# Conv-attention, Mamba and expert hybrid: four key tiles' softmax denominators on TensorE, and one expert bias product per four chunks

## The edit

For a batch's last query tile (t = 7), key tiles 28 to 31 are no longer added by GpSimd and the DMA; `values` multiplies their probabilities by ones right behind their value products and accumulates in PSUM bank 7. The counts of the semaphores are adapted. In the experts, one bias product of 512 columns at the first chunk of a group replaces four of 128 columns.

```diff
+LAST_PE = [28, 29, 30, 31]
...
-        NPOOL, NDMA = len(POOL_TILES), len(DMA_TILES)
+        LPOOL, LDMA = len([k for k in POOL_TILES if k not in LAST_PE]), len([k for k in DMA_TILES if k not in LAST_PE])
+        NPOOL, NDMA = len(POOL_TILES) * (NQ - 1) + LPOOL, len(DMA_TILES) * (NQ - 1) + LDMA
...
+        def tiles_of(kind, t):
+            return kind if t < NQ - 1 else [k for k in kind if k not in LAST_PE]
...
                     for h in range(HEADS):
                         i = mm(PS[DH * h:DH * h + DH, 6, :], XT[:, kt, DH * h:DH * h + DH],
                                PR[:, slot, h, :], start=(kt == 0), stop=(kt == NK - 1))
+                    if t == NQ - 1 and kt in LAST_PE:
+                        pe.wait_ge(x1_done, g)
+                        for h in range(HEADS):
+                            i = mm(PS[DH * h:DH * h + DH, 7, :], ONES[:, 0:DH], PR[:, slot, h, :],
+                                   start=(kt == LAST_PE[0]), stop=False)
                     i.then_inc(pv_done, 1)
...
                     for h in range(HEADS):
-                        mm(PS[DH * h:DH * h + DH, 7, :], ONES[:, 0:DH], ACCD[t % 2][:, h, :], start=True, stop=False)
-                    pe.wait_ge(pool_added, (b * NQ + t + 1) * NPOOL + 1)
+                        mm(PS[DH * h:DH * h + DH, 7, :], ONES[:, 0:DH], ACCD[t % 2][:, h, :], start=(t < NQ - 1), stop=False)
+                    pe.wait_ge(pool_added, pool_count(b, t) + len(tiles_of(POOL_TILES, t)) + 1)
...
                         if g >= 2:
                             pe.wait_ge(x_final, b * NG + g - 1)
-                    mm(PS[:, 4 + g % 2, 128 * n:128 * n + 128], Be[:, :], GTS[g % 2][0:NE, 128 * n:128 * n + 128], start=True, stop=False)
+                        mm(PS[:, 4 + g % 2, :], Be[:, :], GTS[g % 2][0:NE, :], start=True, stop=False, skip_group_check=True)
                     pe.wait_ge(e3_mixed, (b * NK + c + 1) * 3)
...
-                        if kt in DMA_TILES:
+                        if kt in tiles_of(DMA_TILES, t):
...
-                        elif kt in POOL_TILES:
+                        elif kt in tiles_of(POOL_TILES, t):
```

More of the change, by code:

```diff
@@ L347, in hybrid_kernel, with pool_count, dma_count @@
         N_LOADS = 19
-        NPOOL, NDMA = len(POOL_TILES), len(DMA_TILES)
+        LPOOL, LDMA = len([k for k in POOL_TILES if k not in LAST_PE]), len([k for k in DMA_TILES if k not in LAST_PE])
+        NPOOL, NDMA = len(POOL_TILES) * (NQ - 1) + LPOOL, len(DMA_TILES) * (NQ - 1) + LDMA
+        def pool_count(b, t):
+            return b * NPOOL + t * len(POOL_TILES)
+        def dma_count(b, t):
+            return b * NDMA + t * len(DMA_TILES)
+        def tiles_of(kind, t):
+            return kind if t < NQ - 1 else [k for k in kind if k not in LAST_PE]
         wait_alone = Alone(sem("passed"))
@@ L568, in denominators @@
                     pe.wait_ge(x1_done, b * NQ + t + 1)
-                    pe.wait_ge(dma_added, 16 * ((b * NQ + t + 1) * NDMA))
+                    pe.wait_ge(dma_added, 16 * (dma_count(b, t) + len(tiles_of(DMA_TILES, t))))
                     for h in range(HEADS):
-                        mm(PS[DH * h:DH * h + DH, 7, :], ONES[:, 0:DH], ACCD[t % 2][:, h, :], start=True, stop=False)
-                    pe.wait_ge(pool_added, (b * NQ + t + 1) * NPOOL + 1)
+                        mm(PS[DH * h:DH * h + DH, 7, :], ONES[:, 0:DH], ACCD[t % 2][:, h, :], start=(t < NQ - 1), stop=False)
+                    pe.wait_ge(pool_added, pool_count(b, t) + len(tiles_of(POOL_TILES, t)) + 1)
                     for h in range(HEADS):
@@ L820, in sums @@
                             pe.wait_ge(x_final, b * NG + g - 1)
-                    mm(PS[:, 4 + g % 2, 128 * n:128 * n + 128], Be[:, :], GTS[g % 2][0:NE, 128 * n:128 * n + 128], start=True, stop=False)
+                        mm(PS[:, 4 + g % 2, :], Be[:, :], GTS[g % 2][0:NE, :], start=True, stop=False, skip_group_check=True)
                     pe.wait_ge(e3_mixed, (b * NK + c + 1) * 3)
-                    mm(PS[:, 4 + g % 2, 128 * n:128 * n + 128], MIX[c % 2], IDENT, start=False, stop=True).then_inc(e3_summed, 1)
+                    mm(PS[:, 4 + g % 2, 128 * n:128 * n + 128], MIX[c % 2], IDENT, start=False, stop=True, skip_group_check=True).then_inc(e3_summed, 1)
                 experts(0)
@@ L889, in tile @@
                             act.wait_ge(pv_done, b * NQ * NK + old + 2)
[L890 to L893, removed]
+                            if old % NK in tiles_of(POOL_TILES, old // NK):
+                                act.wait_ge(pool_added, pool_count(b, old // NK) + max(2, upto(POOL_TILES, old % NK)) + 1)
+                            if old % NK in tiles_of(DMA_TILES, old // NK):
+                                act.wait_ge(dma_added, 16 * (dma_count(b, old // NK) + upto(DMA_TILES, old % NK)))
                         act.wait_ge(scores_ready, (g - 1) * UNITS + u + 1)
@@ L1119, in tile @@
                                 if t > 0:
-                                    wait_alone(pool, dma_added, 16 * ((g - 1) * NDMA))
+                                    wait_alone(pool, dma_added, 16 * dma_count(b, t))
                                 pool.dma_start(ACCD[t % 2].rearrange("p h q -> p (h q)"), row).then_inc(dma_added, 16)
                             else:
-                                wait_alone(pool, dma_added, 16 * ((g - 1) * NDMA + n))
+                                wait_alone(pool, dma_added, 16 * (dma_count(b, t) + n))
                                 pool.dma_start(ACCD[t % 2].rearrange("p h q -> p (h q)"), row, accum_op=ALU.add).then_inc(dma_added, 16)
-                        elif kt in POOL_TILES:
+                        elif kt in tiles_of(POOL_TILES, t):
                             k = POOL_TILES.index(kt)
@@ L1130, in tile @@
                             else:
-                                pool.wait_ge(pool_added, (g - 1) * NPOOL + k + 1)
+                                pool.wait_ge(pool_added, pool_count(b, t) + k + 1)
                                 g_.tensor_tensor(ACCP[t % 2], ACCP[t % 2], probs, ALU.add).then_inc(pool_added, 1)
```

## What the kernel has to compute

```python
# layer 0, for each of 4 batches: 4 heads of 32, 4096 tokens
scores = jnp.einsum('bhnd,bhmd->bhnm', q * SCALE, k)
attn = jax.nn.softmax(scores, axis=-1)
out = jnp.einsum('bhnm,bhmd->bhnd', attn, v)
x = x + (jnp.einsum('bchw,oc->bohw', out, w_proj) + b_proj[None, :, None, None])
# layer 1, on tokens: layernorm, a forward and a backward Mamba pass (not shown), then
expert_out = jnp.einsum('bnd,edc->bnec', x, expert_w) + expert_b       # 8 experts
# the two best of a softmax router, their weights normalised to sum 1
t = t + jnp.einsum('bnk,bnkc->bnc', top_p, gathered)
```

## Baseline

| | |
|---|---|
| time, median of 3 runs (lowest to highest) | 5956.27 us (5954.52 to 5968.8) |
| profiled execution: own time / span | 5965.16 / 5963.2 us |
| PE busy | 5542.2 us, 93% |
| DVE / ACT / POOL busy | 79% / 67% / 67% |
| chain that ended last, by engine | PE 70%, DVE 17%, ACT 5%, DMA 3%, POOL 2% |
| mean granted TensorE clock | 0.925 of full speed |
| denominators' last products waiting for POOL | 38.6 us in 8 waits (PE and its weight loads together) |
| 800 to 880 us (attention): PE / ACT / POOL busy | 69.34 / 70.98 / 76.19 us, granted clock 1.00 |
| 914 to 930 us (layernorm begins): PE busy | 8.03 us of 16, granted clock 0.73 |
| 1454 to 1524 us (experts): PE / DVE / ACT / POOL busy | 70.00 / 45.74 / 40.66 / 43.23 us, granted clock 1.00 |

### Profiler output for the unedited kernel

The page is one execution under the profiler, slowest core; times in us unless marked ns, Lnnn a source line. Parts: engine busy times, 40 slices in busy tenths (PEclk is TensorE's granted clock), DMA queues, the critical chain, the costliest instruction groups (busy, mean ns, idle before and its releaser), DMA issues.

```text
span 5963.2 us, 86161 instructions
## 1 busy us (share of the span) xinstructions
PE 5542.2 (93%) x28988; PEld 2459.5 (41%) x28988; DVE 4736.1 (79%) x10204; ACT 4002.5 (67%) x9020; POOL 4008.8 (67%) x2938
## 2 busy tenths in 40 slices
PE   5999998997899998899789999899978999979997
PEld 2222225664322222666432222266642222226664
DVE  7888846997788883799688888379968888838985
ACT  1787885664288788566438887856643878875664
POOL 1899995552199999455319999945532989984553
PEclk7999998997799999799779999979977999998997
DMA  2455551000155555100025555500002555550000
GB/s 60 106 115 114 112 113 37 1 1 1 44 116 112 116 109 118 26 1 1 1 56 118 112 116 109 113 16 1 1 1 65 119 112 115 108 105 2 1 1 15
DMA packets 80936, 386.56 MB, mean 65 GB/s; under 512 B 20328, under 2 KB 33520, under 8 KB 39024
## 3 DMA queue, kind: packets, MB, share of 16 engines
q0 software_dynamic: 46080, 335.56, 26.6%
q1 hardware_dynamic: 34416, 45.50, 2.9%
HBM read 10.86 MB, written 8.39 MB: 3 GB/s over the span
## 4 chain that ended last, share of the span: by engine, by line
PE 70%; DVE 17%; ACT 5%; DMA 3%; POOL 2%; issue 2%; SPq 0%; ACTq 0%; DVEq 0%; POOLq 0%
PE PS L562 15%; PE PS L584 14%; PE PS L539 13%; DVE SM L1320 4%; PE PS L801 4%; PE PS L670 3%; DVE AR L1454 2%; PE PS L703 2%; PE PS L724 2%; PE PS L705 2%; PE PS L708 2%; ACT AR L895 2%; PE PS L700 2%; DMA XH<-AR 1%; PE PS L693 1%
## 5 line engine op out<-in xcount | busy, mean ns | idle before, releaser
L895 ACT ACTIVATE AR<-PS,SM 128x512 f32<-128x512 f32 x4096 | 2487.1, 689 | 781.5 <-PE PS L584 746.1
L1313 DVE TENSOR_REDUCE SM<-PS 128x1 f32<-128x512 f32 x3584 | 2223.2, 681 | 343.0 <-PE PS L539 342.0
L1132 POOL TENSOR_TENSOR AR<-AR 128x2048 f32<-128x2048 f32 x320 | 1242.6, 3883 | 61.5 <-ACT AR L895 35.2
L1132 POOL TENSOR_TENSOR XH<-XH,AR 128x2048 f32<-128x2048 f32 x320 | 1241.6, 3880 | 57.2 <-ACT AR L895 31.2
L584 PE MATMUL PS<-QST,KST 98*128 98x512 f16 x3072 | 1136.7, 385 | 74.1 <-ACT AR L895 71.3
L562 PE MATMUL PS<-AR,XT 128*32 128x512 f32 x8192 | 1092.8, 605 | 15.8 <-ACT SM L880 14.8
L539 PE MATMUL PS<-KST,QST 96*128 96x512 f16 x2560 | 992.7, 389 | 11.2 <-DVE SM L1320 10.4
L1149 POOL TENSOR_SCALAR AR<-AR,ConvW 128x128 f32<-128x128 f32 x512 | 304.7, 608 | 657.5 <-ACT AR L946 512.9
L584 PEld LDWEIGHTS PS<-QST,KST 98*128 98x128 f16 x3072 | 288.0, 97 | 1074.0 <-ACT AR L895 881.8
L1454 DVE SCALAR_TENSOR_TENSOR AR<-PS,ConvW,AR 128x128 f32<-128x128 f32 x1536 | 420.3, 343 | 45.5 <-ACT AR L948 34.7
L943 ACT ACTIVATE AR<-PS 128x131 f32<-128x131 f32 x256 | 71.9, 281 | 520.3 <-PE PS L670 520.3
(11 more groups left out here) (238 smaller groups left out, 9009.3 us busy)
## 6 DMA issues: line engine op xcount, KB each, us to landing
AR<-AR POOLq DMA_DIRECT2D x160, 1024.0 KB, 7.0
XH<-AR POOLq DMA_DIRECT2D x160, 1024.0 KB, 7.0
KST<-AR SPq DMA_DIRECT2D x96, 128.0 KB, 2.4
QST<-QS SPq DMA_DIRECT2D x288, 32.0 KB, 1.9
X<-x SPq DMA_DIRECT2D x16, 512.0 KB, 8.1
out<-AR SPq DMA_DIRECT2D x4, 2048.0 KB, 6.3
SM<-QS SPq DMA_DIRECT2D x96, 32.0 KB, 1.9
QST<-MR SPq DMA_DIRECT2D x48, 4.0 KB, 1.7
```

The costliest lines, as they stand in the source:

```text
L895: A(PR[:, (t * NK + kt) % SLOTS, h, :], PS[:, SCORES + (t * UNITS + u) % NS, :], ACT.Exp, scale=SC[:, 2:3]).then_inc(probs_ready, 1)
L1132: g_.tensor_tensor(ACCP[t % 2], ACCP[t % 2], probs, ALU.add).then_inc(pool_added, 1)
L1313: v.tensor_reduce(MX[t % 2][:, h * 4 + qs, kg:kg + 1], PS[:, PLACE["max", t, n] % NM, :], AX.X, ALU.max).then_inc(wide_done, 1)
```

## A guess before measuring

The prediction took TensorE's order to set the end in both places, the end of attention and the experts. 5956 - 16 (attention) - 2 (clock) - 26 (experts) = 5912 us, range 5894 to 5930.

## Measured

New time over old: 0.9915, so faster.

The kernel after takes 5907.4 us (median of 4 runs, 5903.56 to 5915.15) against 5956.41 us: 49 us less, a ratio of 0.9915 with a 95% interval of 0.9898 to 0.9932.

A forecast was written before the change was run, and what follows sets the result against it.

The forecast's parts named there:

- the end of attention: Last query tile of each batch: TensorE's order sets the end, and the turn starts 4.0 us earlier, 16 us in four batches.
- the experts: Expert stage, TensorE always busy: one wide bias product per group saves 0.82 us in each of 32 groups, 26 us.
- the cost of the bias product: Experts: bias product and MIX about 0.42 us each; four bias products 1.68 us a group, one of 512 columns 0.86.
- the ones products: End of attention: four added groups of 1.07 us each on TensorE, ScalarE runs dry, values end 3.4 us later.
- TensorE's wait for GpSimd's sums: End of attention: denominators wait for GpSimd's adds until 926.43 us; adds end near 914.4 us, so the wait goes.
- VectorE's slow normalising operations: End of attention: four operations take 7.30 us beside running GpSimd, 1.12 us once it rests; the slow ones go.
- The turn to columns, 4.0 us earlier: After attention: TensorE's turn of normalised tiles into columns starts at 924.3 us in place of 928.35, 4.0 us earlier.
- The clock, 2 us: End of attention: TensorE's idle stretch, in which its clock falls, gets shorter; 2 us added to the gain.
- The way to end slower: Experts: TensorE waits for MIX every chunk, clock falls to 1.2 GHz, 128 chunks add 220 us; slower by over 0.3%: 0.02.

## Afterwards

### Why the prediction was right, and where its terms were off

The forecast was 5912 us (5894 to 5930), 16 us from the end of attention, 2 us from TensorE's clock there and 26 us from the experts; measured was 5907.4 us. The direction, both places and the sum hold, but the cost of the bias product was put on the wrong cause, the end of attention is set by VectorE and not by TensorE's wait, and several sizes were not those forecast. That the sum is only 5 us off is in part luck: in both places errors of opposite sign cancel.

**Main cause, experts.** With only the 512-column bias product the kernel took 5927.05 against 5956.25 us, 29 of the 49 us. The forecast held that the bias product and MIX cost 0.42 us each, and that a bias product of 512 columns costs 0.86, saving 0.82 us per group of four chunks. This step failed: the columns are only part of the time. A product that contracts over 8 rows between products of 128 rows costs about 0.2 us extra on the way in, and the product behind it 0.2 us more. So the wide product took 1.05 us, not 0.86, and MIX, which the forecast left at 0.42, fell to 0.22 in the three chunks of a group that no longer have a bias product: 4 x (0.41 + 0.42) = 3.32 us became 1.05 + 0.42 + 3 x 0.22 = 2.13, or 1.19 us less per steady group (10.64 to 9.45). The bias products by themselves save 4 x 0.41 - 1.05 = 0.59 us and not 0.82; the other 0.6 us is MIX's, which the forecast did not have. With the bias products padded to 128 rows with zeros and still 128 columns wide, bias and MIX took 0.22 us each and the kernel before fell from 5956.25 to 5908.11 us; that settles it. Six of a batch's eight groups show the full 1.19 us, 28.6 us in all (one of these 24 took 9.80 us and not 9.45), about the 28.2 us that the stage lost. The last group of a batch gains only 0.3 to 0.6 us. From the stage's last-but-one expert products to its end it takes 9.2 to 9.5 us against 8.5 in the first three batches, as the whole group's bias product now stands ahead of the last expert products and the last chunk's sum waits for ScalarE and GpSimd anyway. The first group, part of it at the low clock, took 20.2 to 23.1 us before and 20.5 to 23.8 us after: how long the stage starts at the low clock differs from batch to batch.

The Trainium skill says, in TensorEngine Tiling (Array Packing), section Tiling Modes, that switching the tiling mode "drains the TensorE". The trace agrees, if 8 rows and 128 rows are two modes: 0.22 us for MIX without a switch ahead of it, 0.42 with one.

**End of attention.** With only the ones products the kernel took 5941.2 us, 15 us less; 16 (18 with the clock) were forecast. The forecast named two things that go, TensorE's wait for GpSimd's sums and VectorE's slow normalising operations, and said that TensorE's order sets the end. Only the second mattered: with four GpSimd additions put back that nobody waits for, the operations took 6.74 us again and the kernel 5930.35 us, which is where the bias product alone had brought it (5927.05). In the first batch VectorE saved 7.30 - 1.12 = 6.18 us. The first turn to tokens (the layernorm's first transposes) came 10.35 us after the value products of key tile 27 before the change and 13.00 us after it, so the ones products cost 2.65 us, not 3.4: in the chain that ended last each of the four takes 0.86 to 0.90 us, but part of it fills waits that TensorE had there already. 6.18 - 2.65 = 3.5 us is what is left in that batch at the running sums, products at the opening of the scan stage (57.66 to 54.14 us from the same point). In the four batches together VectorE's operations fell from 26.4 to 4.5 us and the first turn to tokens came 6.4 us later, which leaves 15.5; the stretch became 15.6 us shorter (233.0 to 217.4).

**The turn to columns, 4.0 us earlier.** This step, which took the gain at the start of TensorE's first turn to columns (the transposes of the normalised tiles), failed. That turn came 4.7 us earlier, counted from the value products of key tile 27, but 1.2 us of it were given back before the running sums. Before the change the turn stood 1.3 us behind VectorE's four operations, because the denominators' products, which had waited for GpSimd, ran between; VectorE went on meanwhile, and from the end of those operations to the third turn to columns it took 9.1 us in both kernels. So the gain had to be taken at VectorE, 3.5 us, and not at TensorE's turn.

**The clock, 2 us.** The granted clock from 914 to 930 us rose from 0.73 to 0.92, but from 930 to 945 us it was 0.50 against 0.61 before. The 2 us don't show there: the 15.6 us are accounted for without them. The clock does count in this stage, though, and it varies: with only the ones products, the stretch from the first turn to tokens to the running sums took 38.3 and 38.5 us in two batches at a mean granted clock of 0.69, and 40.9 and 41.3 in the other two at 0.62 and 0.63, while all four batches of the kernel after took 40.9 to 41.3 us. What decides between the two lengths stays open, so a term of 2 us for the clock was no more than a guess.

**The way to end slower**, TensorE waiting for MIX in every chunk with its clock at 1.2 GHz, did not happen: from 1455 to 1515 us TensorE was busy for all 60 us at a granted clock of 1.00.

**VectorE beside GpSimd.** Before the change VectorE's first normalising operation ended at 922.50 us, 0.08 us behind the GpSimd addition that was running when it started, and the third, begun beside the next addition, took 4.33 us in place of 0.34. The Trainium skill says, in SBUF — State Buffer, section Who interferes with whom, that VectorE in a two-port mode, which a `tensor_scalar` like these can enter, and GpSimd take a shared pair of ports for a whole instruction, and that the one that issues second "fully blocks" and does not merely slow down. The trace agrees, if these operations ran in such a mode: each of the two ended only once the addition that was running beside it had ended, 0.08 us and 0.6 us behind it (its end was at 926.42 us for the second, the operation's at 927.01).

### What to carry to other kernels

Look at what stands next to a cheap product before costing it by columns: a product over 8 rows among products over 128 rows made itself and its neighbour dearer by about 0.2 us each, and zero rows took that away without changing a width. Where a helper engine's work runs into the next stage, look for operations of other engines that it stretches, not only for who waits for its result; here, with the wait gone and the work still running, the stretch took 232.7 us against 233.0. Take a gain from the engine that sets the rest of the stage: of the 4.7 us by which another engine started earlier, 1.2 were given back.

### What the runs showed of the hardware

- An f32 product of 128 columns with 128-row weights took 0.22 us (2 records) behind products of the same rows, even right behind a product just as short; so no weight load was exposed there. Behind an 8-row product it took 0.42 us. An 8-row product took 0.41 us with 128 columns and 1.05 with 512, where 128 rows took 0.22 and 0.86.
- VectorE's f32 tensor_scalar of 128 x 128, SBUF to SBUF, took 0.34 us alone and up to 4.33 us beside a running GpSimd addition of 128 x 2048. Its statistics (`bn_stats`) did not suffer: four of them took 0.87 us beside the additions and without them.
